# Four transformer blocks: the landmark block's closing normalization moves into the landmark part, and the two experts are chosen with the instructions for the eight greatest and for replacing them

**Profile.** One profiled execution on the slowest core, in us unless ns is written; L12 is line 12 of the kernel. 1 busy time (PEld: TensorE's weight loads), 2 busy tenths in 40 slices (PEclk: granted clock), 3 DMA queues, 4 the chain that ended last, 5 costly groups with the idle time before them and its releaser, 6 DMA issues.

```text
span 3055.9 us, 57368 instructions
## 1 busy us (share of the span) xinstructions
PE 2705.0 (89%) x21315; PEld 2168.4 (71%) x21315; DVE 2037.2 (67%) x6381; ACT 1936.7 (63%) x4598; POOL 1267.0 (41%) x1316
## 2 busy tenths in 40 slices
PE   5998999999999999998899868998779988699986
PEld 3667888888888888886677645776447765477754
DVE  5886776777676767777656567565685655866555
ACT  4764545555555554555687767777767877678684
POOL 2433444444444434446663118541075610558100
PEclk9999999999999999999899989999889999799996
DMA  5551110100101100000000000000000000000000
GB/s 169 189 203 40 32 33 26 32 29 29 32 25 32 33 28 29 29 22 1 1 1 1 1 8 8 1 1 1 5 11 1 1 1 2 11 5 1 1 2 8
DMA packets 72152, 82.88 MB, mean 27 GB/s; under 512 B 6976, under 2 KB 54208, under 8 KB 71872
## 3 DMA queue, kind: packets, MB, share of 16 engines
q1 hardware_dynamic: 71872, 79.20, 8.0%
HBM read 43.53 MB, written 35.65 MB: 26 GB/s over the span
## 4 chain that ended last, share of the span: by engine, by line
PE 61%; ACT 15%; DVE 13%; issue 2%; POOL 2%; POOLq 0%; DVEq 0%
PE psum L518 10%; PE psum L523 10%; PE psum L882 4%; PE psum L936 3%; ACT work L1012 3%; PE psum L1275 3%; PE psum L1165 2%; ACT work L1318 2%; PE psum L1284 2%; PE psum L490 2%; ACT work L1323 2%; PE psum L919 2%; PE psum L951 2%; PE psum L498 2%; PE psum L928 2%
## 5 line engine op out<-in xcount | busy, mean ns | idle before, releaser
L743 POOL TENSOR_TENSOR work<-work 128x544 f32<-128x544 f32 (+1 forms) x384 | 444.0, 1160 | 651.2 <-DVE work L674 606.8
L518 PE MATMUL psum<-work 128*128 128x136 f32 x3072 | 422.0, 282 | 24.6 <-DVE work L680 23.9
L523 PE MATMUL psum<-work 128*128 128x136 f32 x3072 | 431.8, 285 | 7.7 <-DVE work L674 7.7
L523 PEld LDWEIGHTS psum<-work 128*128 128x128 f32 x3072 | 381.0, 190 | 52.8 <-issue 38.3
L518 PEld LDWEIGHTS psum<-work 128*128 128x128 f32 x3072 | 381.6, 190 | 42.8 <-DVE work L680 32.3
L613 ACT ACTIVATE work<-work 128x544 f32<-128x544 f32 (+1 forms) x320 | 184.8, 589 | 333.5 <-DVE work L680 333.5
L674 DVE SCALAR_TENSOR_TENSOR work<-work,psum 128x544 f32<-128x544 f32 x384 | 276.0, 719 | 110.4 <-PE psum L518 108.6
L680 DVE SCALAR_TENSOR_TENSOR work<-psum,work 128x544 f32<-128x544 f32 x320 | 229.9, 722 | 131.2 <-PE psum L523 93.8
L852 DVE CUSTOM_DVE_ANT_0 work<-psum,c_bias 128x128 f32<-128x128 f32 (+1 forms) x512 | 151.9, 354 | 136.5 <-PE psum L1275 136.4
L882 PE MATMUL psum<-b_wqkv,feat 128*128 128x512 f32 x384 | 197.2, 638 | 46.7 <-ACT work L967 35.9
L1012 ACT ACTIVATE work<-work,small 128x128 f32<-128x128 f32 (+1 forms) x512 | 222.1, 511 | 19.3 <-DVE small L1065 18.8
(11 more groups left out here) (252 smaller groups left out, 6260.3 us busy)
## 6 DMA issues: line engine op xcount, KB each, us to landing
k_turn<-gram SPq DMA_DIRECT2D x64, 256.0 KB, 2.9
k_turn<-kern SPq DMA_DIRECT2D x64, 256.0 KB, 3.1
kern<-work SPq DMA_DIRECT2D x32, 256.0 KB, 2.5
gram<-work SPq DMA_DIRECT2D x32, 256.0 KB, 2.8
kern<-q_turn SPq DMA_DIRECT2D x32, 256.0 KB, 2.4
gram<-k_turn SPq DMA_DIRECT2D x32, 256.0 KB, 2.8
stream<-in_x SPq DMA_DIRECT2D x4, 512.0 KB, 6.3
x<-in_x SPq DMA_DIRECT2D x16, 128.0 KB, 2.4
```

The lines of the kernel that those rows point to most:

```text
L518: mm = pe.matmul(out_of(j), st[:, j, 0:P], st[:, j, :], start=True, stop=True)
L523: mm = pe.matmul(out_of(j), diff[:, j, 0:P], diff[:, j, :], start=True, stop=True)
L743: pool.tensor_tensor(lin[:, :, columns], part[:, :, columns], diff[:, :, columns], ALU.subtract).then_inc(*did("pool.lin"))
```

**Old kernel.**

| what | before |
|---|---|
| median of 3 runs | 3058.26 us (3048.97 to 3064.11) |
| profiled execution, its own time | 3057.25 us |
| its span | 3055.9 us |
| PE busy (TensorE, matmul) | 2705.0 us, 89% |
| DVE busy (VectorE) | 2037.2 us, 67% |
| ACT busy (ScalarE) | 1936.7 us, 63% |
| POOL busy (GpSimd) | 1267.0 us, 41% |
| mean granted TensorE clock | 0.947 of full speed |
| chain of waits that ended last | PE 61%, ACT 15%, DVE 13%, issue 2%, POOL 2% |

**Task.**

```python
x = L0_attn_x                                   # (16, 256, 128)
x = x + ln(landmark_attention(ln(x)))           # 16 heads of 8, 128 landmarks, iterative inverse (6 steps)
x = x + ln(local_ffn(ln(x)))                    # 2 layers: local attention (8 heads of 64, window 64) and gated FFN
x = x + ln(causal_attention(ln(x)))             # 16 heads of 8, bias by distance
x = x + ln(experts(ln(x)))                      # below

# experts: 8 experts of rank 64, the two greatest logits are taken
logits = xf @ Wg.T + bg
top_gates, top_idx = jax.lax.top_k(logits, 2)
top_gates = softmax(top_gates)
h = gelu(einsum('nd,erd->enr', xf, W1))
eout = 2.0 * einsum('enr,edr->ned', h, W2)
out = sum(top_gates[:, :, None] * take_along_axis(eout, top_idx), axis=1)
```

**Modification.** For each sequence, the normalization of the landmark block's output and its addition to the residual are done in the landmark part: for the first three sequences of a lane during the first steps of the lane's next sequence, for the last in steps of its own behind it. The sum now stays in `stream`, and `x_buf` takes the normalized input of each block and the block's output. A sequence of the second part opens with one normalization instead of two, and has two interleaving steps less.

In the experts block, VectorE's `max` writes the eight greatest logits of a token in order, the last six of them are overwritten with the lowest value, and `match_replace` replaces the two that stay in a copy of the logits with the lowest value. ScalarE takes exponentials of the logits, the copy and the greatest; the difference of the first two is the unnormalized gate. The division by the sum of the two is done on the output rather than on the gates. The table `d_order` is gone.

```diff
--- before.py
+++ after.py
@@ -137,7 +137,7 @@
         c_wq, c_wk = sb(top, "c_wq", [P, P]), sb(top, "c_wk", [P, P])
         c_wv = sb(top, "c_wv", [P, P])
         c_bias = sb(top, "c_bias", [P, HEADS_A, KEYS])
-        d_wg, d_bg, d_order = (sb(top, f"d_{n}", [P, EXPERTS]) for n in ("wg", "bg", "order"))
+        d_wg, d_bg = (sb(top, f"d_{n}", [P, EXPERTS]) for n in ("wg", "bg"))
         d_w1 = sb(top, "d_w1", [P, EXPERTS * RANK])
         d_w2 = sb(top, "d_w2", [P, EXPERTS * RANK // P, P])
         gain = [sb(top, f"b_gain{n}", [P, 4, HD_B]) for n in range(2)]
...
@@ -428,7 +428,8 @@
 
         two_ = Signals(nc, top, "nystrom")
         kern_in, gram_in = ([Loads(nc, top, f"load_{name}_lane{lane}") for lane in range(LANES)] for name in ("kern2", "gram"))
-        a_done = {}
+        x_done = {}
+        tokens_of = lambda b: stream[:, TPS * b:TPS * b + TPS, :]
 
         def of_quad(dram, b, g):
 
@@ -566,15 +567,19 @@
                         mm = pe.transpose(b1[:, i * P:(i + 1) * P], rows[:, i * P:(i + 1) * P], ident[:, :])
                     mm.then_inc(*did("pe.x"))
                     yield
+            yield
+            yield
 
         def act_nystrom(lane):
             did, at = two_.of(lane)
             b0, b1, two = psum[:, 2 * lane, :], psum[:, 2 * lane + 1, :], both(lane)
             st, part, lin, diff, sep, turned, rows = views(lane)
             sm = small[lane]
-            for b in a_of[lane]:
+            for n, b in enumerate(a_of[lane]):
                 act.wait_ge(*at("pe.turned"))
                 act.activation(feat[lane], b0[:, 0:SEQ], ACT.Copy).then_inc(*did("act.copied"))
+                if n:
+                    act_rstd(lane)
                 yield
                 act.wait_ge(*at("pe.projected"))
                 act.activation(q_t[lane], b0[:, 0:SEQ], ACT.Identity, bias=bq[:, 0:1], scale=root_scale)
@@ -637,12 +645,17 @@
             st, part, lin, diff, sep, turned, rows = views(lane)
             sm = small[lane]
             v_in = v_ext[lane][:, :, :, 0:HD_A]
-            for b in a_of[lane]:
+            for n, b in enumerate(a_of[lane]):
+                if n:
+                    dve.wait_ge(*at("dve.written"))
+                    dve_stats(lane, tokens_of(a_of[lane][n - 1]))
                 yield
                 dve.wait_ge(*at("pe.projected"))
                 for i in range(TPS):
                     dve.tensor_tensor(v_in[:, i], b1[:, P * i:P * i + P].rearrange("p (h d) -> p h d", d=HD_A),
                                       bv[:, :].rearrange("p (h d) -> p h d", d=HD_A), ALU.add)
+                if n:
+                    dve_scale(lane, tokens_of(a_of[lane][n - 1]), tokens_of(a_of[lane][n - 1]))
                 yield
                 dve.wait_ge(*at("act.qk"))
                 q2 = q_t[lane].rearrange("p (m s) -> p m s", s=2)
@@ -714,9 +727,12 @@
                             x[:, 4 * i:4 * i + 4, 0:HD_A].rearrange("p (k j) d -> p k j d", k=2),
                             bc(sm[:, 24 + 4 * i:28 + 4 * i].rearrange("p (k j) -> p k j", k=2), HD_A), ALU.mult)
                     mark.then_inc(*did("dve.written"))
-                    if g == QUADS - 1:
-                        a_done[b] = at("dve.written")
-                    yield
+                    yield
+            dve.wait_ge(*at("dve.written"))
+            dve_stats(lane, tokens_of(b))
+            yield
+            dve_scale(lane, tokens_of(b), tokens_of(b))
+            yield
 
         def pool_nystrom(lane):
             did, at = two_.of(lane)
@@ -727,8 +743,21 @@
                 two_heads = pick[:, 4 + 2 * (g // 2):6 + 2 * (g // 2)]
                 return src.unsqueeze(1).broadcast_to([P, 2, P]), bc(two_heads, P)
 
-            for b in a_of[lane]:
-                yield
+            def residual(b):
+
+                did_, at_ = seq.of(lane)
+                pool.wait_ge(*x_in[lane].all())
+                pool.wait_ge(*at_("dve.scaled"))
+                pool.tensor_tensor(tokens_of(b), tokens_of(b), x_buf[lane][:, :, :], ALU.add).then_inc(*did_("pool.x"))
+                x_done[b] = at_("pool.x")
+                if b != a_of[lane][-1]:
+                    sp.wait_ge(*at_("pool.x"))
+                    sp.dma_start(x_buf[lane][:, :, :], x_dram[:, TPS * (b + LANES):TPS * (b + LANES) + TPS, :]).then_inc(*x_in[lane].one())
+
+            for n, b in enumerate(a_of[lane]):
+                yield
+                if n:
+                    residual(a_of[lane][n - 1])
                 yield
                 pool.wait_ge(*at("dve.lm"))
                 pool.tensor_tensor(sep, *half_of(0, q_lm[lane]), ALU.mult).then_inc(*did("pool.sep"))
@@ -752,6 +781,9 @@
                         pool.wait_ge(*at("pe.row"))
                         pool.tensor_tensor(sep, *half_of(g + 1, q_lm[lane]), ALU.mult).then_inc(*did("pool.sep"))
                     yield
+            yield
+            residual(b)
+            yield
 
 
 
@@ -791,39 +823,32 @@
                 mark = dve.tensor_scalar(dst[:, i, :], src[:, i, :], mv[:, i, 0:1], rs[:, i:i + 1], ALU.subtract, ALU.mult)
             mark.then_inc(*did("dve.scaled"))
 
-        def dve_residual(lane, x, here, again):
-
-            did, at = seq.of(lane)
+
+        def dve_close(lane, here):
             dve_stats(lane, here)
             yield
             dve_scale(lane, here, here)
             yield
-            if again:
-                dve.wait_ge(*at("pool.x"))
-                dve_stats(lane, x)
-                yield
-                dve_scale(lane, here, x)
-                yield
-
-        def act_residual(lane, again):
+
+        def dve_open(lane, x, here):
+            did, at = seq.of(lane)
+            dve.wait_ge(*at("pool.x"))
+            dve_stats(lane, x)
+            yield
+            dve_scale(lane, here, x)
+            yield
+
+        def act_norm(lane):
             act_rstd(lane)
             yield
             yield
-            if again:
-                act_rstd(lane)
-                yield
-                yield
-
-        def pool_residual(lane, x, here, again):
-            did, at = seq.of(lane)
-            yield
-            pool.wait_ge(*x_in[lane].all())
+
+        def pool_close(lane, x, here):
+            did, at = seq.of(lane)
+            yield
             pool.wait_ge(*at("dve.scaled"))
-            pool.tensor_tensor(x if again else here, x, here, ALU.add).then_inc(*did("pool.x"))
-            yield
-            if again:
-                yield
-                yield
+            pool.tensor_tensor(x, x, here, ALU.add).then_inc(*did("pool.x"))
+            yield
 
         def idle(n):
             for _ in range(n):
@@ -1378,14 +1403,16 @@
 
         def d_views(lane):
             hid, hid_t = (work[lane][:, n, :].rearrange("p (i c) -> p i c", i=TPS) for n in range(2))
-            by_tile = [work[lane][:, 2, 16 * n:16 * n + 16].rearrange("p (i e) -> p i e", i=TPS) for n in range(5)]
-            by_row = [work[lane][:, 2, 128 + TPS * n:128 + TPS * (n + 1)] for n in range(5)]
-            return hid, hid_t, by_tile, by_row
+
+            three, exps = (work[lane][:, 2, 48 * n:48 * n + 48].rearrange("p (i n e) -> p i n e", i=TPS, n=3) for n in range(2))
+            gates = work[lane][:, 2, 96:112].rearrange("p (i e) -> p i e", i=TPS)
+            by_row = [work[lane][:, 2, 128 + TPS * n:128 + TPS * (n + 1)] for n in range(2)]
+            return hid, hid_t, three, exps, gates, by_row
 
         def pe_experts(lane, here):
             did, at = seq.of(lane)
             b0, two, hT = psum[:, 2 * lane, :], both(lane), feats[lane]
-            hid, hid_t, by_tile, by_row = d_views(lane)
+            hid, hid_t, three, exps, gates, by_row = d_views(lane)
             pe.wait_ge(*at("dve.scaled"))
             pe_turn(lane, here)
             yield
@@ -1418,13 +1445,15 @@
 
         def act_experts(lane):
             did, at = seq.of(lane)
-            hid, hid_t, by_tile, (v1, v2, m_, gap, e_) = d_views(lane)
+            hid, hid_t, three, exps, gates, (negative, total) = d_views(lane)
             act_turn(lane, False)
             yield
             yield
             yield
-            act.wait_ge(*at("dve.gap"))
-            act.activation(e_, gap, ACT.Exp).then_inc(*did("act.e"))
+            act.wait_ge(*at("dve.rest"))
+            for i in range(TPS):
+                mark = act.activation(exps[:, i, :, :], three[:, i, :, :], ACT.Exp, bias=negative[:, i:i + 1], scale=1.0)
+            mark.then_inc(*did("act.e"))
             act.wait_ge(*at("pe.hid"))
             act.activation(hid, both(lane), ACT.Gelu).then_inc(*did("act.hid"))
             act.preload_act_table_set(LOG_AND_EXP)
@@ -1438,67 +1467,54 @@
         def dve_experts(lane, here):
             did, at = seq.of(lane)
             b0 = psum[:, 2 * lane, :]
-            hid, hid_t, (logits, gates, hot1, hot2, rest), (v1, v2, m_, gap, e_) = d_views(lane)
```

(114 more changed lines are left out.)

**Effect.** New time over old: 0.9944, so faster.

The kernel after takes 3036.47 us (median of 14 runs, 3031.08 to 3047.55) against 3054.66 us before (14 runs, 3045.96 to 3067.76): a ratio of 0.9944 with a 95% interval of 0.9928 to 0.9961. The profiled execution took 3031.08 us, the fastest of the 14, with a span of 3029.8 us; that of the kernel before took 3057.25 us, near its median.

What follows compares the result with a forecast made beforehand. TensorE was taken to bound both parts. Gains of 17 us from its waits at the experts and 7 us at later boundaries, less 5 us in the landmark part, made 19 us: 3039 us, range 3012 to 3064.

Steps and rivals of the forecast that it cites:

- The total: Whole kernel: likeliest 3039 us, range 3012 to 3064; faster by over 0.5% had a chance of 0.57.
- TensorE's waits in the experts block: Before hidden-layer transposes, output and hidden product: 43 us idle, a third to a half expected to go, some 17 us.
- VectorE's saving: Experts' selection: 18 small operations become 9, less a costlier final scaling; 1.9 us per sequence, 30 us over sixteen.
- the price per operation: Experts' selection on VectorE: 256 ns each, the mean of ranking (341 ns) and reduction (170 ns).
- The boundaries between sequences: Three later boundaries in the second part, where a chain of statistics, logarithm, exponential, scaling and addition goes: 7 us gained.
- the landmark part, forecast to cost 5: Landmark part: VectorE and GpSimd, in fixed order, wait for a normalization before serving other lanes; 5 us lost.
- The other side of the forecast: Landmark part: in-order waits delay four lanes at twelve boundaries, 2 us each; experts' savings vanish behind Gelu; 3080 us; slower: 0.12.

**Why the prediction was right, and where its terms were not.**

The main cause of the measured 0.56% is the shorter selection of the experts, and the moved normalization adds nothing to it that the timing shows. The new experts block alone gave 0.9931 of the time before (0.9912 to 0.9951), the moved normalization alone 1.0059 (1.0037 to 1.0082). With seven small VectorE additions put into the new selection, which brought its mean from 1.06 to 3.60 us (the old one has 3.41), the kernel with the new experts took 1.0041: the gain was gone. Six additions behind the exponential, which cost VectorE as much (2022.7 us busy against 2023.3), left 0.9953.

**The total.** 3039 us was forecast with a range of 3012 to 3064, and 3036.47 was measured. The sum was right for partly wrong reasons, as its terms show.

**TensorE's waits in the experts block, forecast to shrink by 17 us of 43.** In the profile they shrank by 18.5 us, from 43.1 to 24.6, but that the two numbers agree is luck. With the moved normalization alone these waits shrank nearly as much, to 25.7 us, and the kernel was 0.59% slower. With the new experts alone they shrank by only 6.7 us, to 36.4, and the kernel had the whole gain of 0.0069 of 3051 us, 21 us. With the seven additions in the selection they were 35.8 us and nothing of the gain was left. So the step that failed is that the gain was sought in the lane's own chain, from the gates to the weighting and the transposes. With the new experts alone the idle time of TensorE over the whole span fell by 20.0 us (350.9 to 330.9), and most of it lies in waits of other lines. The largest is this: in the kernel before, a selection of 5.3 us held back another lane's statistics on VectorE, these held ScalarE, the experts' Gelu with two table loads of 1.28 us came later, and another lane's projections on TensorE waited up to 7.0 us for ScalarE's copies. With the new experts alone this wait fell from 12.0 to 8.3 us a round, and with the seven additions in the selection it was 12.2 again. Of the lane's own chain, the part behind the exponential carries little: with six additions there the kernel still took 0.9953 (0.9933 to 0.9973) against 0.9931, about a third of the gain by these two ratios, whose intervals overlap.

**VectorE's saving, forecast at 30 us.** The selection and the gates went from 77.1 to 34.7 us, and the output scaling grew from 6.7 to 9.7, so the saving was 39 us. The step that failed is the price per operation, a mean of 256 ns from two groups. The means mix two prices. Of the 32 multiplications by the ranking table, 20 took 0.175 us, and the 12 that started while GpSimd ran a tensor operation took 0.62 us on average. Reductions took 0.17 us in both cases. The new `match_replace` took 0.15 us in both cases (12 of 32 beside GpSimd). The change thus removes the kind of operation that GpSimd stretches, and the old selection took 2.43 us in one lane and 5.26 us in another. The Trainium skill, page "SBUF — State Buffer", section "Who interferes with whom", says that a VectorE instruction with two inputs in SBUF contends with a GpSimd instruction that reads SBUF, that one with a single input outside the two-port modes does not, and that whoever issues first holds the shared ports for its whole instruction. The traces agree for the multiplications, the reductions and `match_replace`: a subtraction of two columns took 0.16 us alone and 1.27 us when it started beside a GpSimd product of 1.25 us.

**The boundaries between sequences, forecast to give 7 us, and the landmark part, forecast to cost 5.** Neither was seen. The landmark part bore the moved work without loss: the first experts output stands at 1796.4 us before and 1796.8 after. The other side of the forecast (3080 us) had VectorE and GpSimd, each in its fixed order, wait for a normalization at the twelve boundaries of that part; these waits cost nothing there. At the later boundaries the move gave next to nothing: the three rounds take 395.9, 392.5 and 392.6 us with the new experts alone and 392.5, 392.6 and 392.5 with the whole change. The failed step is that a shorter opening was counted as time won. It is also two interleaving steps shorter, and these set which lane's projections meet which lane's experts in the shared orders. With the two steps put back in the three later sequences of each lane, and the normalization still moved, all three rounds fell to 389.1 us in the trace. So the shift of two steps took back what the moved work gave. How much that is stays open, for in every kernel timed the length of a round moved only in steps of about 3.4 us, even between the rounds of one execution (399.2 and 402.9 us before). The time of that kernel, 0.9924 (0.9894 to 0.9954), doesn't separate it from the whole change.

**With the old selection the same shift costs.** There the fourth lane's selection came to stand beside GpSimd's longest products and took 7.27 us instead of 5.26, and the rounds were 402.8 us each, where the kernel before had 399.5, 399.2 and 402.9. That is 7 us in three rounds, of the 18 by which the timing has the kernel slower; where the rest arises was not traced. The two halves of the change are not additive: +0.59% for the move alone, but between the new experts alone (0.9931) and both (0.9944) the difference is within the intervals.

**The granted clock** was not in the sum. TensorE spent 61 to 75 us of a round at the lower level (1.2 GHz) before and 58 us after, with the additions in the selection 75 us, and the 2418 matmuls of a round were busy 341 to 344 us before and 337 after. It is tempting to call 4 of the 7 us of a round shorter matmul time, but the traces don't bear such a split out. With the new experts alone a round of 392.5 us has 340 us of matmul time, as much as the round of 399.2 us before, and the whole difference is idle time. With the moved normalization alone matmuls are busy 338 us in a round of 402.8, at the lower level for 72 us. So the lower busy time comes with the moved normalization and its steps, and not with the gain; why was not tried.

**What to carry to other kernels.**

Cost a chain of small VectorE operations by its form: one with two SBUF inputs has two prices, and the second, beside GpSimd, was two to eight times the first here; read minimum and maximum of a group, not the mean. Where several lanes share each engine's order, look behind the chain for the other lanes' instructions that stand after it, for they may be what TensorE waits for. Idle time in front of one block's matmuls is no measure of what a change to that block gives: here it fell by 17 us in a slower kernel and by 7 in a faster one; look at the idle time of the whole span beside it. And a change that alters the number of interleaving steps is two changes; time it with the steps kept as well.

**What the runs showed of the hardware that was not expected.**

- `max` on 128x8 took 142 to 167 ns, `match_replace` 148 to 152 ns plus 79 to 93 ns for a load of the values in front. For `match_replace` and its load it made no difference whether GpSimd ran at their start (12 of 32); `max` never started beside a GpSimd tensor operation in the kernel after, so for it this is not shown.
- A sign change of two columns with `tensor_scalar` (128x2, one input) took 0.168 us alone, but 0.65 us when a GpSimd tensor operation was running at its start (12 of 16). One input does not by itself make an operation safe; the Trainium skill, in the section "Who interferes with whom" of its page "SBUF — State Buffer", excepts the two-port modes, and no run here shows which mode this one took.
- The subtraction that forms the gates took 0.17 us alone and 1.25 us beside GpSimd (6 of 16), seven times as long for the same 128x16.
